# Graph attention with residual and layer norm: x + bo of two of the last four batches by VectorE, three results by ScalarE, and another order of the first and last products

## What was changed

At the end: the sum x + bo of batch 13 is no longer added by TensorE but by VectorE (ADDED is FINAL + 2), as batch 12's already was. The normalised results of batches 9, 10 and 11 go from VectorE to ScalarE, with a shift that GpSimd works out. TensorE does the last chunk of batches 12 and 13 ahead of chunk 2 of batch 15 and of the adding products. At the start: the first K's products are split, so that the product of the high parts of a chunk doesn't wait for the low part of x; 8 + 2 calls of keep_clock stand where there were 10 + 5; ScalarE empties the second K before it converts the second chunk of Wv.

```diff
-    WARM_UP = 10
+    ADDED = FINAL + 2
+    SHIFTED = FINAL - 3
+    WARM_UP = 8
...
+        def on_act(b):
+            return b >= SHIFTED and (b < FINAL or b % 2 == 0)
...
 (GpSimd)
             normalise(LAST, 0)
+            mean_shift(SHIFTED)
             normalise(LAST, 1)
             add_bo(FINAL + 2)
             add_bo(FINAL + 3)
-            rows_low(FINAL + 1)
             rows_low(FINAL + 2)
+            rows_low(FINAL + 3)
             inverse_deviation(FINAL - 2)
-            rows_low(FINAL + 3)
+            mean_shift(FINAL - 2)
             inverse_deviation(FINAL - 1)
+            mean_shift(FINAL - 1)
             final_scales(FINAL)
             final_scales(FINAL + 2)
...
 (ScalarE)
             w_high(V, 0)
+            k_out(1)
             w_high(V, 1)
-            k_out(1)
...
             exps(LAST, 3)
-            rows_high(FINAL + 1)
+            final_result(SHIFTED)
             rows_high(FINAL + 2)
             rows_high(FINAL + 3)
...
-            for b in range(FINAL, NB, 2):
+            for b in (FINAL - 2, FINAL - 1, FINAL, FINAL + 2):
                 final_result(b)
...
 (VectorE)
             mean_and_variance(FINAL - 1)
-            result_of(LAST - 1, A)
             oT_low(LAST, 0)
-            result_of(LAST - 1, B)
             oT_low(LAST, 1)
-            result(FINAL - 1)
-            residual(FINAL)
             for b in range(FINAL, NB):
+                if b < ADDED:
+                    residual(b)
                 moments_of(b)
                 mean_and_variance(b)
...
 (TensorE)
             keep_clock(WARM_UP)
-            for c in range(KC):
-                project(0, K, k_done, (c,))
-                keep_clock((1, 3, 1, 0)[c])
+            first_high_product(0)
+            keep_clock(1)
+            first_low_products(0)
+            keep_clock(1)
+            first_high_product(1)
+            first_low_products(1)
+            first_high_product(2)
+            first_high_product(3)
+            first_low_products(2)
+            first_low_products(3)
             q_of(0)
             k_of(1)
...
             attention_out(LAST, 1)
-            output_projection(FINAL + 3, None, (2,))
-            add_rows(FINAL + 1)
-            add_rows(FINAL + 2)
             output_projection(FINAL, None, (3,))
             output_projection(FINAL + 1, None, (3,))
+            output_projection(FINAL + 3, None, (2,))
+            add_rows(FINAL + 2)
             add_rows(FINAL + 3)
             output_projection(FINAL + 2, None, (3,))
             output_projection(FINAL + 3, None, (3,))
```

More of the change, by code:

```diff
@@ L207, in oT_cells, with final_count, shift_count @@
             return oT_hi[:, u % OT_SLOTS, :], oT_lo[:, u % OT_SLOTS, :]
+        def on_act(b):
+            return b >= SHIFTED and (b < FINAL or b % 2 == 0)
+        def final_count(b):
+            if on_act(b):
+                return final_normed, len([n for n in range(b + 1) if on_act(n)])
+            return normed, len([n for n in range(b + 1) if not on_act(n)])
+        def shift_count(b):
+            return len([n for n in range(b + 1) if on_act(n)])
         def row_parts(b):
@@ L302, in store @@
             def store(b):
[L303 to L306, removed]
+                sp.wait_ge(*final_count(b))
                 sp.dma_start(out[b], row_cells(b)).then_inc(rows_stored[row_slot(b)], 16)
@@ L417, in inverse_deviation @@
                                         ALU.pow).then_inc(rstd_ready, 1)
+            def mean_shift(b):
+                cell = slice(b % GB, b % GB + 1)
+                pool.wait_ge(rstd_ready, b + 1)
+                nc.gpsimd.tensor_scalar(shift[:, cell], mean_var[:, b % GB, 0:1], rstd[:, cell], -1.0,
+                                        ALU.mult, ALU.mult).then_inc(shift_ready, 1)
             def rows_low(b):
-                pool.wait_ge(rows_hi_ready, b - FINAL)
+                pool.wait_ge(rows_hi_ready, b - ADDED + 1)
                 hi, lo = row_parts(b)
@@ L425, in final_scales @@
             def final_scales(b):
-                two, cell = slice(b % GB, b % GB + 2), slice(b % GB, b % GB + 1)
+                two = slice(b % GB, b % GB + 2)
                 pool.wait_ge(mean_ready, b + 2)
@@ L431, in final_scales @@
                 pool.wait_ge(var_ready, b + 2)
+                pool.wait_ge(*final_count(FINAL - 3 if b == FINAL else FINAL - 1))
                 nc.gpsimd.tensor_tensor(rstd[:, two], var_eps[:, two], minus_half[:],
                                         ALU.pow).then_inc(rstd_ready, 2)
-                pool.wait_ge(rstd_ready, b + 2)
-                nc.gpsimd.tensor_scalar(shift[:, cell], mean_var[:, b % GB, 0:1], rstd[:, cell], -1.0,
-                                        ALU.mult, ALU.mult).then_inc(shift_ready, 1)
+                mean_shift(b)
             nc.gpsimd.memset(ident[:], 0.0).then_inc(cleared, 1)
@@ L574, in final_result @@
                 cell = slice(b % GB, b % GB + 1)
-                upto(act, rows_lo_ready, b - FINAL)
-                act.wait_ge(shift_ready, (b - FINAL) // 2 + 1)
-                nc.scalar.activation(row_cells(b), o_bank(b) if b > FINAL else row_cells(b), ACT.Identity, bias=shift[:, cell],
+                upto(act, rows_lo_ready, b - ADDED + 1)
+                act.wait_ge(shift_ready, shift_count(b))
+                nc.scalar.activation(row_cells(b), o_bank(b) if b >= ADDED else row_cells(b), ACT.Identity, bias=shift[:, cell],
                                      scale=rstd[:, cell]).then_inc(final_normed, 1)
@@ L738, in moments_of @@
             def moments_of(b):
-                if b <= FINAL:
+                if b < ADDED:
                     dve.wait_ge(y_added, b + 1)
@@ L747, in mean_and_variance @@
                 dve.wait_ge(moments_ready, b + 1)
+                if b > FINAL:
+                    dve.wait_ge(shift_ready, b - FINAL)
                 nc.vector.bn_aggr(mean_var[:, b % GB, :], moments[:, b % GB, :]).then_inc(mean_ready, 1)
@@ L752, in result @@
                 dve.wait_ge(rstd_ready, b + 1)
-                nc.vector.tensor_scalar(row_cells(b), row_cells(b) if b < FINAL else o_bank(b), mean_var[:, cell, 0:1],
+                nc.vector.tensor_scalar(row_cells(b), row_cells(b) if b < ADDED else o_bank(b), mean_var[:, cell, 0:1],
                                         rstd[:, cell:cell + 1], ALU.subtract, ALU.mult).then_inc(normed, 1)
@@ L899, in x_ready, with project @@
                     pe.wait_ge(xT_lo_ready, KC * (g - 2) + c + 1)
-            def project(u, which, done, chunks=range(KC)):
+            def first_high_product(c):
[12 more added lines that the diff above has]
+                    last.then_inc(k_done, 1)
+            def project(u, which, done):
                 g, m = divmod(u, KC)
                 def ready(c):
-                    if (u, which) == (0, K) and c < KC // 2:
-                        pe.wait_ge(wk_half_lo, 1)
-                    elif u < KC:
+                    if u < KC:
                         pe.wait_ge(w_lo_ready[which], m + 1)
                     x_ready(g, c)
[L912 to L918, removed]
+                three_passes(qk_bank(u, which)[:],
+                             [lambda c: w_hi[which][:, m, P * c:P * (c + 1)],
+                              lambda c: w_lo[which][:, m, P * c:P * (c + 1)]],
+                             [lambda c: xT_hi[g % 2][:, c, :], lambda c: xT_lo[g % 2][:, c, :]],
+                             ready if m == 0 or g == 0 else None).then_inc(done, 1)
             def k_of(u):
@@ L1025, in add_rows @@
                 pe.wait_ge(ident_ready, 2)
-                pe.wait_ge(rows_lo_ready, b - FINAL)
+                pe.wait_ge(rows_lo_ready, b - ADDED + 1)
                 for part in row_parts(b):
```

## The computation

```python
# x: (128, 128, 512), adj: (128, 128, 128), 16 heads of 32
q, k, v = heads(x @ Wq + bq), heads(x @ Wk + bk), heads(x @ Wv + bv)
scores = einsum('bhqd,bhkd->bhqk', q, k) / sqrt(32)
scores = where(adj[:, None] == 0, -inf, scores)
out = einsum('bhqk,bhkd->bhqd', softmax(scores), v)
x = layernorm(x + merge(out) @ Wo + bo)      # no gain, no shift, eps 1e-5
```

## Baseline

| what | us |
|---|---|
| median of 3 runs | 235.76 (235.58 to 235.83) |
| the profiled execution | 236.38 |
| its span on the slowest core | 234.3 |
| TensorE matmuls busy | 222.4 (95%) |
| VectorE busy | 186.7 (80%) |
| ScalarE busy | 161.9 (69%) |
| GpSimd busy | 130.2 (56%) |
| TensorE in the chain that ended last | 79% of the span |

### Its profile

How to read it: one execution, slowest core, us unless ns; L and a number is a source line. 1 busy time by engine, 2 the same in 40 slices (tenths; PEclk the granted TensorE clock), 3 DMA queues, 4 the chain that set the end, 5 groups by cost and what they waited for, 6 DMA issues and landing times.

```text
span 234.3 us, 5377 instructions; the slowest of 8 cores (232.7 to 234.3 us)
## 1 busy us (share of the span) xinstructions
PE 222.4 (95%) x1836; PEld 178.1 (76%) x1836; DVE 186.7 (80%) x354; ACT 161.9 (69%) x619; POOL 130.2 (56%) x150
## 2 busy tenths in 40 slices
PE   7797999999999999999999999999999999999970
PEld 7576777787787878888787888788787878776750
DVE  1617899987887979999795949999795959988982
ACT  3628989995979794839396784829296674948602
POOL 1040263758556759776547357765337244697832
PEclk9999999999999999999999999999999999999996
DMA  6999534089937565667655524364355714344424
GB/s 146 270 299 329 167 88 97 1 192 244 282 88 206 108 179 127 190 171 175 165 128 148 130 78 106 100 155 103 105 122 146 221 42 99 83 115 124 124 90 179
DMA packets 29834, 34.69 MB, mean 148 GB/s; under 512 B 3440, under 2 KB 21616, under 8 KB 29808
## 3 DMA queue, kind: packets, MB, share of 16 engines
q1 hardware_dynamic: 29808, 34.36, 55.4%
HBM read 13.90 MB, written 4.19 MB: 77 GB/s over the span
## 4 chain that ended last, share of the span: by engine, by line
PE 79%; DVE 6%; DMA 4%; SPq 3%; issue 3%; POOL 2%; ACT 1%; POOLq 0%; DVEq 0%; ACTq 0%
PE pT_bank L891 33%; PE kq_bank L891 29%; PE scores L956 6%; PE oy_bank L988 6%; DMA probs<-Wv 4%; PE scores L891 3%; DVE probs L685 2%; POOL probs L399 1%; DVE moments L741 1%; SPq L292 1%; DVE rows L735 1%; DVE moments L744 1%; SPq L270 1%; PE scores L988 1%; DVE turned_probs L712 1%
## 5 line engine op out<-in xcount | busy, mean ns | idle before, releaser
L399 POOL TENSOR_TENSOR probs<-probs,inv_sum 128x512 f32<-128x512 f32 x62 | 65.5, 1062 | 79.7 <-DVE inv_sum L705 79.6
L550 ACT ACTIVATE probs<-probs,neg_max 128x128 f32<-128x128 f32 x256 | 99.1, 393 | 8.5 <-DVE neg_max L693 8.5
L550 ACT ACTIVATION_READ_ACCUMULATOR probs<-probs,neg_max 128x1 f32 x256 | 49.2, 192 | 0.0
L712 DVE STREAM_TRANSPOSE turned_probs<-probs 128x512 f32<-128x512 f32 x62 | 43.0, 694 | 3.6 <-POOL probs L399 3.3
L693 DVE TENSOR_REDUCE neg_max<-probs 128x4 f32<-128x512 f32 x64 | 43.9, 685 | 2.1
L685 DVE TENSOR_TENSOR probs<-scores,mask_add 128x512 f32<-128x512 f32 x64 | 42.9, 671 | 1.4 <-PE scores L956 1.4
L517 ACT ACTIVATE k_all<-kq_bank,bias_cols 128x512 f32<-128x512 f32 (+1 forms) x16 | 10.8, 673 | 31.2 <-PE kq_bank L891 30.8
L891 PE MATMUL kq_bank<-xT_hi,wk_hi 128*128 128x512 f32 x64 | 26.6, 416 | 1.6 <-DVE xT_lo L670 1.5
L891 PE MATMUL pT_bank<-wv_hi,xT_hi 128*128 128x512 f32 x64 | 25.4, 397 | 0.0
L891 PE MATMUL kq_bank<-xT_lo,wk_hi 128*128 128x512 f32 x64 | 25.2, 394 | 0.0
L891 PE MATMUL pT_bank<-wv_lo,xT_hi 128*128 128x512 f32 x64 | 25.0, 391 | 0.0
(11 more groups left out here) (126 smaller groups left out, 418.0 us busy)
## 6 DMA issues: line engine op xcount, KB each, us to landing
probsT<-turned_probs SPq DMA_DIRECT2D x124, 128.0 KB, 2.7
rows<-x SPq DMA_DIRECT2D x16, 256.0 KB, 4.3
result<-rows SPq DMA_DIRECT2D x16, 256.0 KB, 2.3
x_raw<-xT SPq DMA_DIRECT2D x8, 256.0 KB, 3.8
probsT<-xT SPq DMA_DIRECT2D x4, 256.0 KB, 5.4
adj_in<-adj SPq DMA_DIRECT2D x16, 64.0 KB, 5.9
probs<-Wv SPq DMA_DIRECT2D x4, 256.0 KB, 10.1
rows<-xT SPq DMA_DIRECT2D x4, 256.0 KB, 10.0
```

The source lines that it names most:

```text
L399: nc.gpsimd.tensor_tensor(probs[two][:, heads(i), :], probs[two][:, heads(i), :], inv_sum[:, two, heads(i)].unsqueeze(2).broadcast_to([P, ...
L550: last = nc.scalar.activation(probs[two][:, h, :], probs[two][:, h, :], ACT.Exp, bias=neg_max[:, two, h:h + 1], accum_out=exp_sum[:, two, ...
L712: nc.vector.transpose(turned_probs[:, half, :, i % 2, :, :].rearrange("p b j c -> p j b c"), probs[u % 2][:, heads(i), :].rearrange("p j ( ...
```

## A guess before measuring

TensorE was taken as bound at the start by its wait for kq_bank, then busy nearly throughout, with VectorE's chain setting the end: 235.76 - 0.5 (start) - 0.7 (end) = 234.56, say 234.6 us, range 233.9 to 235.5.

## On the chip

About level: a run takes 0.42% less time than it did.

| | before | after |
|---|---|---|
| median, 22 runs each | 236.31 us | 235.49 us |
| ratio of the runs (95% interval) | | 0.9958 (0.9941 to 0.9974) |
| profiled execution | 236.38 us | 236.18 us |
| its span, slowest core | 234.3 us | 234.1 us |
| mean span of its 8 cores | 233.4 us | 232.4 us |

The kernel is faster by 0.42%, about 1.0 us.

A forecast was written before the change was run, and what follows sets the result against it.

The forecast's parts named there:

- the end: Last batches, chain through VectorE: batch 12's residual starts earlier, batch 13's new residual lengthens the chain; net 0.7 us earlier.
- the 0.5 us for the start: Second Q product: ScalarE empties kq_bank before converting the second V chunk, TensorE resumes about 0.6 us earlier; 0.5 us counted.
- the residual of batch 12: At the end, on VectorE: with batch 12's bank full near 223.1 us, it follows oT_low and starts about 1.4 us earlier.
- the new residual of batch 13: At the end, on VectorE: it lengthens the same chain as batch 12's residual by 0.7 us.
- TensorE's last chunk: At the end: with two adding products fewer it ends about 0.4 us earlier and does not bind.
- ScalarE's extra result: ScalarE takes one result more ahead of the copies of probsT: about 0.25 us net, covered by their slack.
- Scales, last result and store: After the last statistics at the end: these follow unchanged.
- The split of the first K: At the start: the first K can end some 0.7 us sooner, but what follows waits for V's load; nothing counted.
- The way to the other side: Start: fewer fillers drop TensorE's clock to 1.2 GHz, scores about 5 us later, some 238 us; chance of slower 0.06.

## Afterwards

### Why the prediction was right, and where it was not

The kernel before took 235.76 us in the runs shown with it; 234.6 us was forecast, a ratio of 0.995, and the ratio measured is 0.9958 (0.9941 to 0.9974), with a median of 235.49 us against 236.31. Direction and size hold: 1.2 us forecast, about 1.0 us measured. The split into terms holds for the end and fails for the start, so the nearness of the total is in part luck: without the 0.5 us for the start the same sum gives 235.1 us, a ratio of 0.997, near the upper end of the interval.

**The main cause is the end.** With the end changed alone, the mean span of the cores fell by 0.70 us (233.64 to 232.94), and in the whole change the way from TensorE's last transposes to the end of the program is 15.74 us instead of 16.54 on the mean of 8 cores. Inside it, the order of TensorE's last products carries the gain: with x + bo of batch 13 added by VectorE and results 9 to 11 on ScalarE as in the change, but chunk 2 of batch 15 and two adding products ahead of batch 12's last chunk, the last statistics ended 11.30 us after the transposes instead of 10.20, and the gain was gone (mean span 0.26 us above the kernel before). The order needs the other part of the new end, too: in the kernel before, VectorE did batch 11's result from 223.73 to 224.28 us, ahead of batch 12's residual, which left room for only about 0.4 us (an estimate; the order alone was not run).

**Term by term, the end.** The prediction had the residual of batch 12 starting 1.4 us earlier, bound by VectorE's oT_low and no longer by the bank: it starts 1.55 us earlier (7.00 to 5.44 us after the transposes), right behind oT_low. It had the new residual of batch 13 lengthening the chain by 0.7 us: the last statistics are 0.83 us earlier, so it cost 0.7. TensorE's last chunk was to end 0.4 us earlier and not bind: it ended 9.00 us after the transposes instead of 9.46. ScalarE's extra result was to be covered by slack: the products that need its copies of probsT start 2.35 us after the transposes, as before (2.36). Scales, last result and store were to be unchanged: the last result starts 1.78 us after the last statistics instead of 1.66 on every core, and the end of the span comes 5.53 us after them instead of 5.51 on the mean. The second of GpSimd's additions of eps lasts 0.33 us instead of 0.19, as it runs beside a VectorE instruction that reads and writes SBUF alone (batch 13's result, 0.52 us), where the same result was read from a bank before (0.78 us). The Trainium skill, "SBUF — State Buffer", section "SBUF: two separate sides", says that a pair of ports shared by VectorE and GpSimd is held for a whole instruction, and the other engine blocked, when VectorE runs in a two-port mode (or has two inputs in SBUF, against a GpSimd instruction that reads SBUF). The trace agrees: the addition started at 228.77 us and ended at 229.10, just after VectorE's instruction ended at 229.06. That this instruction runs in such a mode isn't shown here; the trace has only its 0.52 us.

**The step that failed** is the one on the start: "the new order puts the emptying first, so TensorE resumes about 0.6 us earlier ... I count 0.5 us". Put into the kernel before alone, that order made it 0.49 us slower on the mean span (ratio 1.0025, 0.9999 to 1.0052). Part of that went with more cores at a low clock: on the cores whose granted clock was 0.9885 or more it was 0.29 us slower. Two things were wrong. The wait read on the slowest core was not that of the others: there the first V chunk was converted only at 17.77 us and held the emptying back; on three of the eight cores V had landed in time, and the second Q started 1.10 us after the first scores already, the least in any profiled run. And ScalarE's conversion of V, put behind the emptying, makes VectorE's low parts late, so the masking starts 3.16 us after the first scores instead of 2.56, the third Q starts 0.43 us later for that, and the third scores 0.55 us later (12.76 us after the second instead of 12.21). On the mean over all profiled cores the way from the first to the third scores is 22.42 us with the early emptying and 22.15 with the late one.

**The split of the first K** was counted as nothing. Alone, with its fewer fillers, it gave 0.16 us on the mean span (ratio 0.9974, 0.995 to 0.9999), barely clear of noise. The reason given, that all that follows waits for the load of V, was only true of some cores: on the rest the first scores set what follows.

**The way to the other side**, fewer fillers and so a lower clock, was feared for the 24 products of Q and the second K, at about 5 us. In the profiled runs at most 6 of these 24 ran at the lower clock on any core, all in Q. The rest of the slow ones lay in the first K. Of the 24 products of the first K and Q, 5.2 per core ran at 1.2 GHz (0.43 us apart) with the 8 + 2 filler calls (keep_clock) of the change, 1.5 with the 10 + 5 of the kernel before, and 0.1 with 10 + 6 around the split products. The core that had most of them in the profiled run of the change, 12, was the slowest, at 234.1 us, 1.9 us over the median of the cores. On the mean it hardly shows: the first scores start at 17.59, 17.53 and 17.28 us with these three starts, and over all executions of the split alone 1.45 cores had a granted clock below 0.9885, against 1.40 in the kernel before. The Trainium skill, "TensorE: Matmul & The Clock Gate", section "What's actually happening", says that the throttled state is the default and activity releases it. This agrees with cores that began their first products 0.43 us apart, and with the fall after idle stretches (1.63 us on the slowest core). Which core is hit differs from run to run; on core 2 the idle stretch was a wait for the high part of x.

**What stays open.** The parts measured alone on one chip sum to -0.70 - 0.16 + 0.49 = -0.37 us of mean span (0.9985 as a product of their ratios), and the whole change gives -1.0 us by its ratio, with an interval of -1.4 to -0.6, on another chip. A part of the gap goes with the clock: on the cores with a granted clock of 0.9885 or more, the same three parts sum to -0.89 - 0.11 + 0.29 = -0.71 us. Whether the parts help each other or the chips differ in how often a core loses its clock at the start was not tested. What the earlier emptying costs inside the whole change isn't shown either: the whole change with the emptying late again had a ratio of 0.9954 (0.9933 to 0.9974), which its own 0.9958 can't be told from. And with the clock kept by more fillers the whole change did no better (0.9973, 0.9955 to 0.9991); why is open.

### What to carry to other kernels

At the end of a kernel, give the bank that opens the last engine's chain its final products first, and do the work that only later banks need behind them, once the last engine itself is free at that time: here that is worth 1.1 us, more than the 0.7 us of work that was added to the chain. Before a wait that is read on the slowest core is priced, look at it on all cores: if it depends on a load, it is a different wait on each. And what moves up in an engine's program order moves something else down; follow that one to its readers, too.

### What the runs showed of the hardware that wasn't expected

- From the third scores on the kernel is almost a clock: the distances from one unit's scores to the next are 13.44, 10.54, 10.54, 11.55 and then 13.26 us nine times. All but the fourth, fifth and sixth of these are equal within 0.02 us on all 64 cores of the eight profiled runs, and the sixth within 0.05 us. The fourth and the fifth, at 74 to 101 us, are longer on 18 of the 64 cores, by 0.07 to 0.87 us together; the longest had TensorE wait 0.7 us for a load of turned probabilities. The rest of the difference between cores arises before the third scores, which start at 38.43 to 41.41 us.
- The profile's record of the granted clock misses part of the start. On core 1 of the kernel after, products were 0.43 us apart up to 9.5 us, while the windows 5 to 8 and 8 to 12 us both show a granted clock of 1.00. The distance of the products is the safer reading there.
- An addition by GpSimd of 2 elements in each partition takes 0.19 us, and 0.33 to 0.34 us beside VectorE's SBUF-to-SBUF result of 0.52 us, on all cores of every kernel with the new end. It is no matter of the new end: in the kernel before an addition of 1 element took 0.37 us beside such a result of 0.55 us, and without one, in the kernel after, 0.20.
